# Perceiver block: batch 0's keys and V projected in the setup, and queries stored without zero blocks

**Profiler page.** One profiled execution on the slowest core, in us unless ns is written; L12 is line 12 of the kernel. 1 busy time (PEld: TensorE's weight loads), 2 busy tenths in 40 slices (PEclk: granted clock), 3 DMA queues, 4 the chain that ended last, 5 costly groups with the idle time before them and its releaser, 6 DMA issues. The chain is left out here.

```text
span 1780.4 us, 53770 instructions
## 1 busy us (share of the span) xinstructions
PE 1602.9 (90%) x23612; PEld 1154.2 (65%) x23612; DVE 1144.0 (64%) x2221; ACT 981.3 (55%) x1721; POOL 266.4 (15%) x221
## 2 busy tenths in 40 slices
PE   4499999999999999999999999999975588888887
PEld 2256677666666766666766666666653477777776
DVE  6466665666666566666556666655684678777871
ACT  4356666666666666666666666666543244444442
POOL 0422111112211111211111121111001011111100
PEclk9799999999999999999999999999987799999999
DMA  5663344444334444433444433343322000000000
GB/s 175 160 181 99 99 111 118 117 121 125 99 99 113 117 113 118 131 99 99 117 119 118 129 109 99 99 117 78 81 64 72 0 7 7 6 6 7 1 6 12
DMA packets 82265, 158.00 MB, mean 89 GB/s; under 512 B 39504, under 2 KB 47968, under 8 KB 81264
## 3 DMA queue, kind: packets, MB, share of 16 engines
q1 hardware_dynamic: 82032, 154.57, 32.2%
HBM read 67.43 MB, written 8.39 MB: 43 GB/s over the span
## 5 line engine op out<-in xcount | busy, mean ns | idle before, releaser
L645 DVE TENSOR_REDUCE mx<-ring 128x1 f32<-128x512 f32 x768 | 478.4, 682 | 74.1 <-PE ring L811 74.1
L594 ACT ACTIVATE PR<-sc 128x512 f32<-128x512 f32 (+1 forms) x832 | 451.4, 596 | 88.6 <-PE sc L839 88.4
L528 POOL TENSOR_TENSOR cTl<-ctx_w,cTh 128x1024 f16<-128x1024 f32 x120 | 198.9, 1657 | 939.1 <-ACT cTh L554 912.4
L855 PE MATMUL out_ps<-PR,V 128*32 128x64 f32 x13312 | 284.6, 222 | 3.0
L640 DVE SCALAR_TENSOR_TENSOR Kl<-ring,bk_c,Kh 128x512 f16<-128x512 f32 (+1 forms) x256 | 162.1, 634 | 192.1 <-ACT Kh L572 192.1
L855 PEld LDWEIGHTS out_ps<-PR,V 128*32 128x32 f32 x13312 | 212.4, 109 | 112.6 <-issue 87.6
L572 ACT ACTIVATE Kh<-ring,bk_c 128x512 f16<-128x512 f32 (+1 forms) x256 | 152.1, 595 | 235.4 <-PE ring L789 233.0
L811 PE MATMUL ring<-KS,QS 96*128 96x512 f16 x768 | 246.7, 382 | 16.7 <-DVE mx L645 5.9
L839 PE MATMUL sc<-QS,KS 128*128 128x128 f16 (+1 forms) x3328 | 255.2, 219 | 0.6 <-ACT PR L594 0.3
L839 PEld LDWEIGHTS sc<-QS,KS 128*128 128x128 f16 (+1 forms) x3328 | 217.5, 99 | 54.4 <-issue 1.2
L802 PE MATMUL ring<-wvh,cTh 128*128 128x256 f16 (+1 forms) x832 | 227.5, 273 | 1.6 <-DVE Kl L640 1.6
(11 more groups left out here) (179 smaller groups left out, 1779.6 us busy)
## 6 DMA issues: line engine op xcount, KB each, us to landing
ctx_w<-in_ctx_T SPq DMA_DIRECT2D x32, 1601.0 KB, 7.3
KS<-Kh SPq DMA_DIRECT2D x512, 100.1 KB
KS<-Kl SPq DMA_DIRECT2D x256, 100.1 KB
QS<-q_rows SPq DMA_DIRECT2D x32, 192.0 KB, 3.2
q_rows<-qh SPq DMA_DIRECT2D x16, 256.0 KB, 4.7
xN<-in_x SPq DMA_DIRECT2D x4, 512.0 KB, 5.6
q_rows<-ql SPq DMA_DIRECT2D x8, 256.0 KB, 4.9
out_dram<-res SPq DMA_DIRECT2D x8, 256.0 KB, 2.1
```

The lines of the kernel that those rows point to most:

```text
L528: pool.tensor_tensor(cTl[n % 2][:, :, w], ctxT[n % 2][:, :, w], cTh[n % 2][:, :, w], ALU.subtract).then_inc(ctx_split, 1)
L594: act.activation(PR[p_buf(b, t)][0:m, 512 * (j % 2):512 * (j % 2) + 512], sc[j % SC][0:m, :], ACT.Exp).then_inc(exped, 1)
L645: dve.tensor_reduce(mx[:, p, g:g + 1], bank[:, :], AX.X, ALU.max).then_inc(out_ring["B"], 1)
L855: last = pe.matmul(out_ps[32 * j:32 * j + 32, e, o, :], with_ones(b.par, t, h, r), PR[p_buf(b, t)][0:r, TQ * h:TQ * h + TQ], start=(t == 0 ...
```

**Old kernel.**

| what | before |
|---|---|
| median of three runs | 1782.7 us (1781.05 to 1784.05) |
| profiled execution, its own time | 1782.2 us |
| its span | 1780.4 us |
| TensorE busy (matmul) | 1602.9 us, 90% |
| VectorE busy | 1144.0 us, 64% |
| ScalarE busy | 981.3 us, 55% |
| GpSimd busy | 266.4 us, 15% |
| TensorE busy, 40 to 60 us, granted clock | 0.00 us, 0.67 then 0.50 |
| TensorE busy, 400 to 1300 us, granted clock | 883.35 us, 1.00 |
| QS<-q_rows, 32 loads | 192 KB each, 3.2 us to landing |
| KS<-Kh and KS<-Kl, 512 and 256 loads | 100.1 KB each |
| issue of the 1 KB load of b_q in the setup | 0.43 us |

**Task.**

```python
# x: 32 x 64 x 256; ctx: 32 x 1601 x 256; 16 heads of 16
x = x + xattn(layernorm(x), ctx, ctx)     # this stage holds the change
x = x + time_and_channel_mix(layernorm(x))
x = x + ffn(layernorm(x))                 # ternary weights, hidden 1024

def xattn(Q, K, V):
    q = split_heads(Q @ W_Q + b_Q)
    k = split_heads(K @ W_K + b_K)
    v = split_heads(V @ W_V + b_V)
    s = einsum('bhqd,bhkd->bhqk', q, k) / sqrt(16)
    o = einsum('bhqk,bhkd->bhqd', softmax(s), v)
    return merge_heads(o) @ W_O + b_O
```

**Patch.** Three things are done. Batch 0's keys and V are projected inside the setup block, after the queries, with the setup's PSUM banks, and SyncE issues the loads of its key and query rows there. The 1/4 of the scores is multiplied into W_Q and b_Q, and the queries are split straight from PSUM into qh and ql, without the padded copy. They are stored without zeros, 2 MB in four stores; GpSimd clears the QS buffers once, and each batch's queries are loaded into their places, in six loads of 16 partitions where there was one of 96.

```diff
-    q_rows = nc.dram_tensor("q_rows", (96, NPAIR, NB * P), F16, kind="Internal").ap()
+    q_rows = nc.dram_tensor("q_rows", (2, D, TOK), F16, kind="Internal").ap()
...
+def load_key_rows(sp, keys, par, o, low):
+
+    for p in range(4 * o, 4 * o + 4):
+        r = 32 * (p % 4)
+        for blk in ((2,) if low else (0, 1)):
+            src = keys.Kl if low else keys.Kh
+            sp.dma_start(keys.KS[par][32 * blk:32 * blk + 32, p, 0:NKEY],
+                         src[r:r + 32, o, 0:NKEY]).then_inc(keys.ks_full[o][par], 16)
+
+
+def load_query_rows(sp, keys, q_rows, n):
+
+    for blk, low in ((0, 0), (1, 1), (2, 0)):
+        src = q_rows[low, :, n * TQ:n * TQ + TQ].rearrange("(p e d) t -> e d p t", e=2, d=DK)
+        for e in range(2):
+            at = 32 * blk + DK * e
+            sp.dma_start(keys.QS[n % 2][at:at + DK, :, TQ * e:TQ * e + TQ],
+                         src[e]).then_inc(keys.qs_full[n % 2], 16)
...
# setup, SyncE
-                for p in range(NPAIR):
-                    o, r = p // 4, 32 * (p % 4)
-                    sp.wait_ge(q_lo, NQ * (o + 1))
-                    sp.wait_ge(q_hi, NQ * (o + 1))
-                    for blk, src in ((0, qh), (1, ql), (2, qh)):
-                        sp.dma_start(q_rows[32 * blk:32 * blk + 32, p, :],
-                                     src[r:r + 32, o, :, :].rearrange("p b t -> p (b t)")).then_inc(q_out, 16)
+                for o in range(NC):
+                    sp.wait_ge(q_hi, NQ * (o + 1))
+                    sp.dma_start(q_rows[0, P * o:P * o + P, :], qh[:, o, :]).then_inc(q_out, 16)
+                    sp.wait_ge(q_lo, NQ * (o + 1))
+                    sp.dma_start(q_rows[1, P * o:P * o + P, :], ql[:, o, :]).then_inc(q_out, 16)
+                sp.wait_ge(k_high, NG)
+                load_key_rows(sp, keys, 0, 0, False)
+                sp.wait_ge(out_ring["K"], NG)
+                load_key_rows(sp, keys, 0, 0, True)
+                sp.wait_ge(rows_set, 1)
+                sp.wait_ge(q_out, 16 * 2 * NC)
+                load_query_rows(sp, keys, q_rows, 0)
+                sp.wait_ge(k_high, 2 * NG)
+                load_key_rows(sp, keys, 0, 1, False)
+                sp.wait_ge(out_ring["K"], 2 * NG)
+                load_key_rows(sp, keys, 0, 1, True)
                 sp.wait_ge(c_in, 16 * 6)
-                sp.wait_ge(q_out, 16 * 3 * NPAIR)
...
# setup, VectorE
+                        w = slice(512 * n, 512 * n + 512)
+                        dve.wait_ge(q_hi, o * NQ + n + 1)
+                        dve.scalar_tensor_tensor(ql[:, o, w], ps_q[(o * NQ + n) % 4][:, :], bqs[:, o:o + 1], qh[:, o, w],
+                                                 ALU.add, ALU.subtract).then_inc(q_lo, 1)
+                        if o == NC - 1:
+                            split_ctx(0, n)
+                for i, (o, g) in enumerate(k_uses):
+                    dve.wait_ge(k_high, i + 1)
+                    low_keys(dve, keys.Kl, keys.Kh, ps_t[i % 4], bk_c, o, g).then_inc(out_ring["K"], 1)
+                for g in range(NG):
+                    split_ctx(1, g)
...
# setup, TensorE
+                for i, (o, g) in enumerate(k_uses):
+                    pe.wait_ge(ctx_split, g + 1)
+                    if i >= 4:
+                        pe.wait_ge(out_ring["K"], i - 3)
+                    key_matmuls(pe, ps_t[i % 4], wkh, wkl, cTh[0], cTl[0], o, g).then_inc(in_ring["K"], 1)
+                for u in range(v_uses):
+                    if u < 4:
+                        pe.wait_ge(out_ring["K"], len(k_uses) - 3 + u)
+                    else:
+                        pe.wait_ge(out_ring["V"], u - 3)
+                    value_matmuls(pe, ps_t[u % 4], wvh, wvl, cTh[0], cTl[0], u).then_inc(in_ring["V"], 1)
...
# attention, SyncE
-                    sp.dma_start(QS[q.par][0:96, :, :],
-                                 q_rows[:, :, bass.ds(q.n * P, P)]).then_inc(qs_full[q.par], 16)
+                    else:
+                        sp.wait_ge(rows_set, 2)
+                    load_query_rows(sp, keys, q_rows, q.n)
...
# attention, TensorE
-                for i, n in enumerate(K_USES):
-                    if i >= RING:
-                        pe.wait_ge(out_ring["K"], i - RING + 1)
-                    key_use(None, fixed(0), n)
-                pe.wait_ge(out_ring["K"], COUNT["K"])
                 for n in range(len(NUMBERED)):
                     key_use(fixed(0), fixed(1), n)
```

More of the change, by code:

```diff
@@ L1 @@
 from contextlib import ExitStack
+from dataclasses import dataclass
 import numpy as np
@@ L90 @@
 NUMBERED = numbered(USES)
-K_USES = [n for n, u in enumerate(NUMBERED) if u[0] == "K"]
 def ring_slot(q, n):
-    if q is None:
-        return K_USES.index(n) % RING
     return (n + q.n * len(USES)) % RING
@@ L109, in previous_in_slot @@
         kind, _, j = NUMBERED[m]
-        if not (kind == "K" and batch == q.n and not with_k) and not (kind == "F" and batch < 2):
+        absent = ((kind == "K" and batch == q.n and not with_k) or (kind == "F" and batch < 2)
+                  or (kind == "V" and batch == 0))
+        if not absent:
             first = {"K": -1, "F": 2}.get(kind, 0)
@@ L153, in fixed, with key_matmuls, value_matmuls @@
     return Batch(n, n // 2, n % 2, n)
+def key_matmuls(pe, bank, wkh, wkl, ch, cl, o, g):
+    w = slice(512 * g, 512 * g + GW[g])
+    ow = slice(P * o, P * o + P)
+    terms = [(wkh, ch), (wkl, ch), (wkh, cl)]
+    for i, (wt, ct) in enumerate(terms):
+        for c in range(NC):
+            last = pe.matmul(bank[:, 0:GW[g]], wt[:, c, ow], ct[:, c, w],
+                             start=(i == 0 and c == 0), stop=(i == 2 and c == NC - 1))
+    return last
+def value_matmuls(pe, bank, wvh, wvl, ch, cl, u):
+    for i in range(2):
+        t = 2 * u + i
+        if t >= KT:
+            continue
+        r = rows(t)
+        w = slice(P * t, P * t + r)
+        for c in range(NC):
+            for ct, wt in ((ch, wvh), (ch, wvl), (cl, wvh)):
+                last = pe.matmul(bank[0:r, D * i:D * i + D], ct[:, c, w], wt[:, c, :],
+                                 start=(c == 0 and ct is ch and wt is wvh),
+                                 stop=(c == NC - 1 and ct is cl))
+    return last
@@ new lines, in high_keys, with low_keys, keep_values @@
+def high_keys(act, Kh, bank, bk_c, o, g):
+    return act.activation(Kh[:, o, 512 * g:512 * g + GW[g]], bank[:, 0:GW[g]], ACT.Identity, bias=bk_c[:, o:o + 1])
+def low_keys(dve, Kl, Kh, bank, bk_c, o, g):
+    w = slice(512 * g, 512 * g + GW[g])
+    return dve.scalar_tensor_tensor(Kl[:, o, w], bank[:, 0:GW[g]], bk_c[:, o:o + 1], Kh[:, o, w],
+                                    ALU.add, ALU.subtract)
+def keep_values(act, V, bank, u):
+    r = rows(2 * u)
+    nt = 2 if 2 * u + 1 < KT else 1
+    return act.copy(V[0:r, 2 * u:2 * u + nt, :, 0:DK],
+                    bank[0:r, 0:D * nt].rearrange("p (t h d) -> p t h d", t=nt, d=DK))
@@ new lines @@
+@dataclass
+class Keys:
+    Kh: object
+    Kl: object
+    KS: object
+    V: object
+    QS: object
+    in_ring: dict
+    out_ring: dict
+    k_high: object
+    ks_full: list
+    qs_full: list
+    rows_set: object
+    k_rows_set: list
+def load_key_rows(sp, keys, par, o, low):
[5 more added lines that the diff above has]
+                         src[r:r + 32, o, 0:NKEY]).then_inc(keys.ks_full[o][par], 16)
@@ L190, in perceiver_kernel, with sems2, pair2, setup_block @@
             ctx_high, ctx_split, q_out = (st2.enter_context(nc.semaphore(n)) for n in ("ctx_high", "ctx_split", "q_out"))
+            def sems2(name, kinds):
+                return {k: st2.enter_context(nc.semaphore(f"{name}_{k}")) for k in kinds}
+            def pair2(name):
+                return [st2.enter_context(nc.semaphore(f"{name}{i}")) for i in range(2)]
+            keys = Keys(Kh=sb2("Kh", [P, NC, KPAD], F16), Kl=sb2("Kl", [P, NC, KPAD], F16),
+                        KS=[sb2("KS0", [P, NPAIR, KPAD], F16)], V=[sb2("V0", [P, KT, NH, DK + 1], F32)],
+                        QS=[sb2("QS0", [P, NPAIR, P], F16)],
+                        in_ring=sems2("in_ring", "KVBRMF"), out_ring=sems2("out_ring", "KVBRMF"),
+                        k_high=st2.enter_context(nc.semaphore("k_high")),
+                        ks_full=[pair2(f"ks_full{o}") for o in range(NC)], qs_full=pair2("qs_full"),
+                        rows_set=st2.enter_context(nc.semaphore("rows_set")), k_rows_set=pair2("k_rows_set"))
             ctx = (t["ctx_T"], ctxT, cTh, cTl, ctx_full, ctx_high, ctx_split)
-            setup_block(nc, t["x"], t["w_q"], t["b_q"], t["w_k"], t["b_k"], t["w_v"], t["b_v"], t["ident"], t["half"],
-                        q_rows, ident, ident16, half, halfq, spread, xN, wkh, wkl, wvh, wvl, bq_c, bk_c, bv_c,
+            setup_block(nc, t["x"], t["w_q"], t["b_q"], t["w_k"], t["b_k"], t["w_v"], t["b_v"], t["ident"], t["half"], half,
+                        q_rows, keys, ident, ident16, spread, xN, wkh, wkl, wvh, wvl, bq_c, bk_c, bv_c,
```

(134 more changed lines are left out.)

9 lines of the change are left out of this document (3 added, 6 removed).

**After the run.** Change in run time: +4.3%.

The changed kernel takes 1857.45 us, the median of four runs (1850.7 to 1866.84), against 1781.88 us before, also of four: 1.0428 times as long, 95% interval 1.0387 to 1.0469. The forecast was 1829 us, with a range up to 1850.

The account below looks back on a forecast made before the run. From the third batch on the attention stage was taken as bound by TensorE, its early needs coming through one SyncE queue. 1782.7 - 20 (setup) + 66 (waits) = 1829 us, range 1792 to 1850 us.

Parts of the forecast that it names:

- Five more issues in front of the key rows: SyncE's queue, each batch: six query loads ahead of the key rows, 0.43 to 0.6 us each, 2.1 to 3.1 us.
- No more than 0.5 us of slack: Key rows before the first maxima matmul: slack 0.5 us or less, so TensorE stands about 2.2 us in 30 batches, +66 us.
- that a step grows by the wait alone: Attention steps: the forecast added only TensorE's wait, 1.7 to 2.8 us, say 2.2 us, in each of 30 batches.
- The setup's gain: Setup: batch 0's projection falls into TensorE's idle stretch; setup ends near 64 us, first scores near 89 us, about -20 us.
- The way to the other side: Key-row loads: quick issues and over 2 us of slack, no batch waits, 1763 us; faster by over 0.2% given 0.11.

**Why the prediction was right in direction and too low in size.**

**The main cause.** The changed kernel is 74 to 76 us slower because each batch's queries come in six loads in place of one, and SyncE issues all six between the end of the scores of the batch two back and the key rows that TensorE waits for. With one load of the same bytes and packets (though not of the right values) the changed kernel took 1765.7 us in place of 1857.5. With the same six loads, of the right values, issued a step earlier into a third buffer, it took 1759.7 us. With nothing but the split into six made in the kernel before, that took 1916.5 us in place of 1780.

**Five more issues in front of the key rows: right.** The forecast took 0.43 to 0.6 us each, 2.1 to 3.1 us per step. Measured were 3.21 us on average for six against 0.58 us for one, 2.63 us more. The Trainium skill, "DMA: Bandwidth & Descriptors", Issuing engines are not separate DMA queues, calls the time on the sequencer for starting a DMA usually small relative to the DMA itself. For these loads of 16 KB it is not: 0.45 to 0.7 us of issue each, as the mean over a batch's six, beside 1.8 us from issue to landing.

**No more than 0.5 us of slack, so a wait of about 2.2 us in 30 steps, +66 us: right to about a tenth.** TensorE stood 2.3 us on average ahead of the first maxima matmul of a step, where it had stood 0.3 us on average before. Over the 29 steps from batch 2 to 31 its idle time rose by 59 us (from 21.3 to 80.5), 2.04 us per step. Of the 2.63 us more of issue the slack thus took 0.6 us.

**The step that failed: that a step grows by the wait alone.** The steps from batch 2 to 31 grew by 86.4 us in all, 27.2 us more than TensorE's idle time did: the same matmuls took 1133.7 us in place of 1106.5. The cause is the granted clock, which fell from 1.00 to 0.50, that is from 2.4 to 1.2 GHz, near the end of 14 of the waits, and the matmuls behind ran at half speed: in one step it was 0.50 from 1026 to 1028 us and 0.67 from 1028 to 1030, after TensorE had stood for 3.02 us until 1024.4. In these steps it was at 0.50 for 58 us in all, which by this estimate costs 29 us. Filling the wait with 20 matmuls of no use brought the granted clock from 400 to 1300 us from 0.97 to 1.00 and the kernel from 1857.5 to 1835.7 us. That is 22 us of the 27 that the sum lacked. The filling took about 2.3 us per step (1172.2 us busy in place of 1106.5, over 29 steps), which is longer than some of the waits were, and may have cost the rest; this was not tried.

**The setup's gain, forecast at 20 us: right in kind, too large.** The first scores came 12.3 us sooner. GpSimd's clear of the key buffer (5.67 us), which the change puts right after the layer norm's power, held up VectorE: one of its 16 normalising operations took 5811 ns in place of some 405, and the query matmuls began 6.3 us later (31.18 us, not 24.92). With the clears held back, on the kernel with one query load, the first scores moved from 94.98 to 88.52 us and the median from 1765.7 to 1758.8 us. The rest of the 8 us lies behind the setup: from the first maxima matmul to the first scores went 26.8 us (70.24 to 97.04), where the forecast had 25 (64 to 89). The Trainium skill, "SBUF — State Buffer", Who interferes with whom, says that VectorE in a two-port mode and GpSimd take a shared pair of ports for a whole instruction, and the later one blocks fully. The trace agrees in part: one operation, begun 0.01 us behind the clear of 5.67 us, ended only when the clear had ended, and those behind the clears had their usual length; but the one of 1120 ns is recorded as begun 0.03 us ahead of the clear of QS and was held up as well. That the normalising operation runs in such a mode is not shown by the trace.

**The sum.** Forecast: -20 + 66 = +46 us. From the traces: -12.2 for what lies ahead of batch 2, +59.2 of waits, +27.2 of slower matmuls, and -0.2 behind, +74 us. The 27 us of the clock and the 8 us missing from the setup's gain, less the 7 us by which the waits came out shorter, put the time above the range, whose top was 1850 us.

**The way to the other side, that no batch waits and 1763 us are left:** it did not come about, as each of the 30 batches waited. Its number is near the 1765.7 us of the kernel with one load, partly by luck: that kernel lies 14 us under the kernel before (1779.75 us, run beside it), not 20.

**What to carry to other kernels.**

Before a load is split, look at what its queue issues next, and who waits for that: count issues, not bytes, when they stand between a release and what the busiest engine needs. Where the wait in front of that engine is already about zero, each microsecond of issue beyond the slack is paid in every step, and a wait of TensorE can be paid a second time through the clock. If the small loads are wanted, give them a buffer more and issue them where the queue is idle, and keep a long GpSimd clear away from VectorE's operations on the critical path.

**What the runs showed of the hardware that was not expected.**

- The granted clock fell to 0.50 near the end of waits of only 1.8 to 3.2 us in a stretch with TensorE otherwise busy, and stayed there with the engine fully busy again for over 2 us. It did so in 14 of the 29 steps; behind the longest wait, of 3.27 us, it stayed at 1.00.
- The issue time of a load follows neither its bytes nor its packets alone. Six loads of 16 partitions took SyncE 3.21 us with 16 KB each and 4.38 us with 32 KB each (in the kernel before), with 128 packets each in both cases. Three of 32 partitions, 32 KB and 256 packets each, took 1.44 us. One load with all 768 packets took 0.58 us, with 96 KB as with 192 KB.
- One VectorE operation was stretched from 0.4 to 5.8 us by one clear on GpSimd, while the median of its 16 stayed at 404 ns.
